# A third weight block scaled before pair 1's transpose, and the low words taken in smaller pieces, at the opening of a gathered two-stage product

## The diff under test

Two dummy products fewer are issued ahead of the first real one. VectorE scales weight block 2 before it transposes pair 1, and ScalarE takes the second half of pair 0's high words and widens block 2 before pair 1's high words. GpSimd takes the low words of the first four blocks in two pieces of two blocks each, and goes through all of pair 0 before pair 1. TensorE multiplies pair 0 by block 2 before it starts on pair 1's high words.

```diff
-    WARM = (5, 18)
+    WARM = (5, 16)
@@ gpsimd
-            def first_low(pair, h):
-                ks = slice(h * KH, (h + 1) * KH)
-                if h:
+            def first_low(pair, ks):
+                if ks.start >= KH:
                     pool.wait_ge(s_xthi, pair + 1)
                 else:
                     pool.wait_ge(s_first[pair]["xt_hi"], 1)
-                if pair == 0 and h == 0:
+                if pair == 0 and ks.start < KH:
                     pool.wait_ge(s_first[0]["xt"], 1)
                 else:
                     pool.wait_ge(s_xt, pair + 1)
                 nc.gpsimd.tensor_tensor(xt_lo[pair][:, ks, :], xt[pair][:, ks, :], xt_hi[pair][:, ks, :].bitcast(fp32),
-                                        ALU.subtract).then_inc(s_xtlo if h else s_first[pair]["xt_lo"], 1)
+                                        ALU.subtract).then_inc(s_xtlo if ks.start >= KH else s_first[pair]["xt_lo"], 1)
...
-            for h in range(2):
-                for pair in range(TWO):
-                    first_low(pair, h)
+            first_low(0, slice(0, 2))
+            first_low(0, slice(2, KH))
+            first_low(0, slice(KH, KT))
+            first_low(1, slice(0, 2))
+            first_low(1, slice(2, KH))
+            first_low(1, slice(KH, KT))
@@ scalar
             first_high(0, 0)
+            first_high(0, 1)
+            widen(2)
             first_high(1, 0)
-            widen(2)
-            first_high(0, 1)
             widen(3)
@@ vector
             first_turn(0)
             first_turn(1)
+            scale_w(2)
             transpose(1, 1, 0, 1)
-            for k in range(2, KT):
+            for k in range(3, KT):
                 scale_w(k)
@@ tensor
                 for k in range(2):
                     first_part(0, xt_lo, k)
+                pe.wait_ge(s_first[0]["xt_lo"], 2)
+                first_blocks(0, 2)
                 pe.wait_ge(s_first[1]["xt_hi"], 1)
                 for k in range(2):
                     first_part(1, xt_hi, k)
-                first_blocks(0, 2)
                 pe.wait_ge(s_first[1]["xt_lo"], 1)
                 for k in range(2):
                     first_part(1, xt_lo, k)
+                pe.wait_ge(s_first[1]["xt_lo"], 2)
                 first_blocks(1, 2)
```

## The computation

```python
# x: (128, 64, 1024) float32, condition: (128,), weights: (16, 64, 64) float32
# w_q: (1024, 1024) int8, scale and bias: (1024,) float16
W = weights[condition]
h = einsum('bct,bcd->bdt', x, W)
w = w_q.astype(float16) * scale[None, :]
out = x + einsum('bsi,io->bso', h, w) + bias
```

## The kernel as it stood

| | before |
|---|---|
| median of 3 runs | 555.38 us (554.37 to 555.77) |
| profiled execution, its own time | 554.68 us |
| its span | 552.9 us |
| granted TensorE clock, mean of the span | 1.0 |
| PE busy | 547.5 us (99%) |
| DVE, ACT, POOL busy | 422.0, 391.0, 439.1 us |
| PE's share of the chain that ended last | 97% |
| scaling one weight block, DVE line 490, mean | 1208 ns |
| widening one weight block, ACT line 345, mean | 1049 ns |
| low words of 128x512, POOL line 279, mean | 1291 ns |
| low words of 128x1024, POOL line 257, mean | 2408 ns |
| weight loads of the last eleven dummy products, start and length | 6.72 us, 2.34 us |
| issue of the DMAs for weight blocks 2 and 3, sync queue, start and length of two | 3.08 us, 0.90 us |

### One profiled run, no edit

The page is one execution under the profiler, slowest core; times in us unless marked ns, Lnnn a source line. Parts: engine busy times, 40 slices in busy tenths (PEclk is TensorE's granted clock), DMA queues, the critical chain, the costliest instruction groups (busy, mean ns, idle before and its releaser), DMA issues.

```text
span 552.9 us, 9463 instructions
## 1 busy us (share of the span) xinstructions
PE 547.5 (99%) x2333; PEld 436.2 (79%) x2333; DVE 422.0 (76%) x464; ACT 391.0 (71%) x591; POOL 439.1 (79%) x200
## 2 busy tenths in 40 slices
PE   8999999999999999999999999999999999999997
PEld 4788888888888888888888888888888888888885
DVE  6888777787787787787787777877777877877865
ACT  4987776767767667767667767777676676676673
POOL 2589888887877977877978878878778779779785
PEclk9999999999999999999999999999999999999999
DMA  8957646656556656557556466566565575574333
GB/s 236 261 138 253 219 165 197 200 177 192 186 172 211 187 164 210 174 176 223 173 172 208 171 190 196 174 199 187 167 215 183 176 206 174 172 221 159 115 114 115
DMA packets 57307, 102.70 MB, mean 186 GB/s; under 512 B 6449, under 2 KB 40498, under 8 KB 57298
## 3 DMA queue, kind: packets, MB, share of 16 engines
q1 hardware_dynamic: 56402, 101.80, 59.4%
q10 hardware_dynamic: 896, 0.79, 0.4%
HBM read 69.01 MB, written 33.55 MB: 186 GB/s over the span
## 4 chain that ended last, share of the span: by engine, by line
PE 97%; DMA 1%; SPq 1%; DVE 0%; issue 0%; ACT 0%; DVEq 0%
PE g_ps L578 86%; PE o_ps L640 11%; DMA xq<-in_x_dram 1%; PE g_ps L667 0%; SPq L202 0%; SPq L189 0%; DVE xt L469 0%; DVE w L490 0%; ACT w L345 0%; PE g_ps L594 0%; DVEq L89 0%; SPq L204 0%; DVE res L536 0%; DVEq L535 0%
## 5 line engine op out<-in xcount | busy, mean ns | idle before, releaser
L578 PE MATMUL g_ps<-w,xt_lo 128*128 128x512 f32 x1016 | 402.3, 396 | 0.0
L578 PE MATMUL g_ps<-w,xt_hi 128*128 128x512 f32 x1016 | 401.6, 395 | 0.4 <-ACT w L345 0.3
L340 ACT ACTIVATE gg<-g_ps 64x512 fp32r<-64x512 f32 x252 | 149.3, 592 | 122.0 <-PE g_ps L578 118.8
L578 PEld LDWEIGHTS g_ps<-w,xt_lo 128*128 128x128 f32 x1016 | 191.3, 188 | 46.2
L578 PEld LDWEIGHTS g_ps<-w,xt_hi 128*128 128x128 f32 x1016 | 190.5, 188 | 46.6 <-ACT w L345 0.8
L263 POOL TENSOR_TENSOR res<-res,both 128x1024 f32<-128x1024 f32 x62 | 149.7, 2414 | 87.7 <-DVE both L497 87.7
L475 DVE TENSOR_TENSOR gg<-g_ps,gg 64x512 fp32r<-64x512 f32 x252 | 173.6, 689 | 48.2 <-ACT gg L340 42.2
L497 DVE TENSOR_TENSOR both<-o_ps,low 64x1024 f32<-64x1024 f32 x124 | 151.6, 1222 | 68.9 <-ACT low L363 66.9
L257 POOL TENSOR_TENSOR xt_lo<-xt,xt_hi 128x1024 fp32r<-128x1024 f32 x62 | 149.3, 2408 | 9.3 <-ACT xt_hi L327 9.3
L267 POOL TENSOR_TENSOR res<-res,bias_bc 128x1024 f32<-128x1024 f32 x64 | 137.8, 2154 | 0.0
L363 ACT ACTIVATE low<-o_ps 64x1024 f32<-64x1024 f32 x124 | 125.6, 1013 | 3.1 <-PE o_ps L640 1.6
(11 more groups left out here) (39 smaller groups left out, 36.0 us busy)
## 6 DMA issues: line engine op xcount, KB each, us to landing
res<-in_x_dram SPq DMA_DIRECT2D x64, 512.0 KB, 4.4
xq<-in_x_dram SPq DMA_DIRECT2D x252, 128.0 KB, 3.1
out_dram<-res SPq DMA_DIRECT2D x62, 512.0 KB, 3.0
out_dram<-res SPq DMA_DIRECT2D x3, 256.0 KB, 2.4
xq<-in_x_dram ACTq DMA_DIRECT2D x4, 128.0 KB, 3.6
wq_words<-in_L_ffn_w_q_dram SPq DMA_DIRECT2D x4, 128.0 KB, 4.4
table<-in_L_cond_weights_dram SPq DMA_DIRECT2D x2, 256.0 KB, 5.4
wq_words<-in_L_ffn_w_q_dram ACTq DMA_DIRECT2D x4, 64.0 KB, 2.9
```

The costliest lines, as they stand in the source:

```text
L340: nc.scalar.activation(gg[two][b][rows(b), cols(h)], g_ps[two][h][rows(b), :], ACT.Copy).then_inc(s_ghi, 1)
L578: last = nc.tensor.matmul(g_ps[two][h][:, :], part[two][:, k, :], w[:, k, cols(h)], start=(k == 0 and part is xt_hi), stop=(k == KT - 1 an ...
```

## Expected

The prediction took TensorE to bound the kernel, busy for 99% of the span. Fewer dummies (0.43 us) plus removed waiting (0.91 us) gave 1.34 us, less some 0.1 us for tight handoffs: 554.1 us, range 553.2 to 555.2.

## Timing with the edit

The edit hardly moved the run time (-0.24%).

The kernel after takes 554.35 us (median of 12 runs, 553.26 to 554.95) against 555.52 us (12 runs) before: ratio 0.9976, 95% interval 0.9965 to 0.9987. That is 1.17 us less, a gain clear of the noise but smaller than 0.3%. The profiled execution took 553.26 us, with a span of 551.4 us.

A forecast was written before the change was run, and what follows sets the result against it.

The forecast's parts named there:

- sum of 1.34 us: TensorE's opening: 0.43 us from two fewer dummies plus 0.91 us of waiting removed, before the deduction for handoffs.
- tight handoffs: In the opening: some 0.1 us taken off the predicted saving of 1.34 us.
- The waiting term: TensorE between 9.20 and 12.91 us: 0.91 us waiting for pair 1's words and weight block 2 all but vanishes.
- The single steps: Opening: block 2 wide near 10.6 us, pair 1's high words ready near 11.4, its low words near 12.3.
- The dummies' term: Ahead of TensorE's first real product: two fewer dummies, 0.213 us apart, save 0.43 us; it starts at about 8.77.
- The way to the other side: Opening: fewer dummies let the clock fall back; twelve products cost 2.6 us, end near 556.7 us; slower given 0.05.
- The smaller miss: Opening, called likelier than the clock falling back: weight block 2 landing late takes back part of the 0.91 us.
- That time saved in the opening moves the end: After the opening TensorE does not pause, so time saved there should move the end by as much.

## Review

### Why the prediction was right

The forecast was 554.1 us, most likely within 0.3% of before, from a sum of 1.34 us less 0.1 us for tight handoffs. The time is 554.35 us, 1.17 us less than before, and pair 2's first product moved from 25.34 to 24.21 us, by 1.13 us.

**The main cause** is that weight block 2 is scaled, widened and used in the time in which pair 1's data is still on its way. Before, VectorE sat idle 1.10 us for that data with the scaling of block 2 behind it in its order, and TensorE then waited for pair 1's words and for block 2, whose first product came at 12.91 us; after, it comes at 10.94. With block 2 alone returned to its old place on the three engines, and all else of the change kept, the ratio to before is 0.9997 (0.9988 to 1.0007): the gain is gone. With the early block 2 and eighteen dummies the ratio is 0.9978 (0.9969 to 0.9987): it is all there. No run moved block 2 alone into the kernel before, so it is shown to be needed, not to be enough.

**The waiting term** (0.91 us, from twelve products in the 3.7 us between the first product and block 2's) was right. Over twenty products the waiting fell from 1.00 to 0.11 us, a gain of 0.89. The single steps held as well: block 2 was forecast wide near 10.6 us and was at 10.73; pair 1's high words near 11.4 and were at 11.55, both behind by less than the 0.21 us by which the weight words landed later in this trace.

**The dummies' term** (0.43 us for two dummies, with the first product at 8.77 us) held only in part, and it is not a term that stands by itself. In the trace after, the first product came only 0.23 us sooner, at 8.97 us, since its high words were ready at 8.92 us and not at 8.70: the weight words had landed 0.21 us later. The dummies no longer held it, the words did; its weight load waited 0.51 us for ScalarE. That is the 0.2 us by which pair 2's 1.13 us falls short of the sum's 1.34. With the dummies taken out alone the kernel takes what it took before (1.0001, 0.9990 to 1.0012) and pair 2 begins no sooner, at 25.47 us, because the wait for block 2 hangs on pair 1's data and swallows any earlier start. With block 2 early they can count, by about 0.56 us in the one trace with eighteen, in which the words came early, but the timed runs with sixteen and with eighteen do not differ (0.9976 and 0.9978), and a price of 0.4 us is neither shown nor excluded by them. So it is in part luck that the sum of the two terms came within 0.1 us of the measured gain: the runs bear out the waiting term, not the addition.

**The two halves of the reordering are not alike.** With TensorE's order put back and block 2 still early on VectorE and ScalarE, a part of the gain stays: ratio 0.9987 (0.9978 to 0.9996). In its trace TensorE waits for pair 1's high words after eight products, until 12.01 us, and pair 2 begins 0.73 us later than in the kernel after, counted from the first weight scaling. With block 2 late and TensorE still taking it first, the kernel is behind before: ratio 1.0028 (1.0013 to 1.0043), in the one traced execution in part by the clock.

**The way to the other side** that was named, the clock falling back, did not occur in the kernel after: the granted clock reads 1.00 throughout its opening, and its first twenty real products take 0.239 us each. It is real, though, for a longer wait. With block 2 late and TensorE still taking it first, TensorE idled 2.35 us, the granted clock then read 0.50 from 15 to 18 us, and about 1.6 us more were lost. The smaller miss that was named, block 2's words landing late, did not show either: VectorE scaled block 2 from 8.45 us without waiting for a transfer.

**That time saved in the opening moves the end** was right: after pair 2's first product both kernels run the same products without a wait that the change touches, and the pause ahead of pair 2 is 0.43 us from start to start in both. From pair 2's first product to the end of the span the traces differ by 0.4 us (527.6 before, 527.2 after), 0.3 us of it one pause near the end that nothing here explains.

What stays open is the worth of the finer low words. With the low words of four blocks taken in one piece again, TensorE waited for GpSimd until 9.90 us, and pair 2 began 0.49 us later counted from the first scaling, but the timed ratio (0.9987, 0.9975 to 1.0000) does not part it from the kernel after.

### What to carry to other kernels

Where the bounding engine starts up behind several producers, find the transfer that each wait hangs on, and give every engine whatever is already there while the last transfer is still coming; move the consumer's order along with the producer's: here the producers' new order alone kept a part of the gain (0.9987), and the consumer's alone lost (1.0028). Savings ahead of such a wait do not add up: take the later of the two arrivals, not the sum. Where the gain is about a microsecond, compare traces from the event that starts the chain, here the landing of the first weight words, or of pair 1's data in the kernel before, and not from the start of the span. The Trainium skill says the same of the search in "Perfetto Trace Analysis", section "Optimization Strategy": find the gaps on the contended engine, find the semaphore behind each, and make that dependency start sooner. The traces here agree, with the gap of about 0.9 us that block 2's earlier scaling closed.

### What the runs showed that was not expected

The landing of the first weight words varies: VectorE's first scaling starts anywhere from 4.48 to 5.38 us in the eight traces, though the transfers ahead of it were not changed. The kernel before hardly feels this, as its chain hangs on pair 1's data, which varies on its own: in the four traces whose chain runs through it, pair 1's transpose starts at 9.41, 9.49, 9.55 and 9.90 us. The kernel after hangs on the weight words or on the dummies.

The dummies speed up at different moments. Their weight loads are 0.43 us apart at first and 0.21 us later (512 columns at 1.2 and at 2.4 GHz), and the step comes between about 4.6 us (in the variant with block 2 late) and 7.1 us (with eighteen dummies); the granted clock reads 1.00 on both sides of it. So a fixed number of dummies ends at a time that differs by more than two of them are worth: the weight loads of the sixteen end between 7.48 us (with block 2 late) and 8.63 (with the dummies taken out alone). The Trainium skill, "TensorE: Matmul & The Clock Gate", Part 1, says that one kernel shows different numbers of products at the lower rate from run to run; these traces agree, with two to eight of the last group of dummies at the wider spacing.

In the variant with block 2 late, twelve runs split: five, with a mean granted clock of 0.999 or 1.0, took 555.22 to 555.73 us, and seven, with 0.996 to 0.999, took 556.79 to 558.80. Only one, of 558.11 us, was traced, and it has the granted clock at 0.50 from 15 to 18 us; that the fall makes the difference in the others is likely, not shown. The five lie 0.1 to 0.6 us above the median of before beside them (555.16 us), less than the 0.8 to 1.0 us that TensorE's order was expected to cost there.
